# Resident expert weights, the first ffn's results added in memory, and residual adds moved to TensorE and the DMA

**Trace summary.** One profiled execution on the slowest core, in us unless ns is written; L12 is line 12 of the kernel. 1 busy time (PEld: TensorE's weight loads), 2 busy tenths in 40 slices (PEclk: granted clock), 3 DMA queues, 4 the chain that ended last, 5 costly groups with the idle time before them and its releaser, 6 DMA issues. The chain is left out here.

```text
span 1239.1 us, 25318 instructions
## 1 busy us (share of the span) xinstructions
PE 1023.7 (83%) x6868; PEld 811.1 (65%) x6869; DVE 809.6 (65%) x3466; ACT 637.9 (51%) x1861; POOL 886.1 (72%) x921
## 2 busy tenths in 40 slices
PE   6679999999999999999878899958888885588840
PEld 3457777777777777777667677737776774466630
DVE  3677777887777788777657634448888865143323
ACT  2267677777777777767741143335565553122210
POOL 0688899888889998888627635514887887477770
PEclk9699999999999999999985599979999997699975
DMA  5100111011111109990026233332443211399979
GB/s 179 35 21 18 53 53 43 9 51 52 51 52 51 52 11 419 417 405 7 1 93 188 68 101 107 92 114 68 123 121 89 53 24 24 88 235 241 231 137 388
DMA packets 94188, 141.39 MB, mean 114 GB/s; under 512 B 26080, under 2 KB 75800, under 8 KB 89900
## 3 DMA queue, kind: packets, MB, share of 16 engines
q1 hardware_dynamic: 62556, 115.13, 27.3%
q0 software_dynamic: 31568, 25.51, 10.2%
HBM read 59.21 MB, written 90.48 MB: 121 GB/s over the span
## 5 line engine op out<-in xcount | busy, mean ns | idle before, releaser
L556 ACT ACTIVATE pr<-sm,nmax 125x125 f32<-125x125 f32 (+1 forms) x512 | 224.6, 443 | 8.5 <-DVE nmax L704 8.2
L823 POOL TENSOR_TENSOR pr<-pr,rinv 125x250 f32<-125x250 f32 (+1 forms) x256 | 203.1, 814 | 16.7 <-DVE rinv L711 16.7
L811 POOL TENSOR_TENSOR rot<-rot,cst 128x500 f32<-128x500 f32 x128 | 149.3, 1166 | 58.2 <-DVE rot L722 56.5
L1869 POOL DMA_INDIRECT xe<-c_xr,c_rowi x128 | 155.6, 1216 | 40.6 <-issue 37.3
L704 DVE CUSTOM_DVE_ANT_0 sm<-Sp,cst 125x125 f32<-125x125 f32 (+1 forms) x512 | 150.0, 349 | 30.5 <-issue 28.7
L563 ACT COPY prT<-PT 125x750 f32<-125x750 f32 x128 | 100.7, 786 | 130.9 <-PE PT L417 130.9
L417 PEld LDWEIGHTS PT<-cst,pr 125*125 125x125 f32 x768 | 93.8, 188 | 52.0 <-issue 51.3
L417 PE MATMUL PT<-cst,pr 125*125 125x125 f32 x768 | 117.0, 289 | 9.3 <-POOL pr L823 9.1
L408 PE MATMUL Sp<-kT,qT 64*125 64x125 f32 (+1 forms) x1024 | 117.7, 349 | 0.3 <-DVE nmax L704 0.3
L446 PE MATMUL Pj<-wo,oT 128*125 128x256 f32 x768 | 101.9, 282 | 1.4 <-DVE oT L689 1.4
L446 PEld LDWEIGHTS Pj<-wo,oT 128*125 128x125 f32 x768 | 98.2, 186 | 5.6 <-DVE oT L689 1.6
(11 more groups left out here) (280 smaller groups left out, 2465.4 us busy)
## 6 DMA issues: line engine op xcount, KB each, us to landing
xs<-wraw SPq DMA_DIRECT2D x32, 1024.0 KB, 23.2
xe<-wraw SPq DMA_DIRECT2D x16, 530.0 KB, 5.2
ffn_x<-xe SPq DMA_DIRECT2D x32, 265.0 KB, 4.2
ffn_wgu<-in_L_ffn_w_gate_up_dram SPq DMA_DIRECT2D x32, 256.0 KB, 4.0
xin<-in_x_dram SPq DMA_DIRECT2D x16, 500.0 KB, 4.1
b_xg<-xs SPq DMA_DIRECT2D x39, 128.5 KB, 2.0
acc<-wraw SPq DMA_DIRECT2D x9, 512.0 KB, 7.3
b_w<-in_L_ffn_W_dram SPq DMA_DIRECT2D x16, 256.0 KB, 5.4
```

The source lines that it names most:

```text
L556: e = act.activation(pr[:, t % 2, hd, c], sm[:, t % 2, hd, c], ACT.Exp, bias=nmax[:, t % 2, it, hd:hd + 1], scale=-1.0, accum_out=sums[:, ...
L811: pool.tensor_tensor(turned, turned, cst[:, C_SIN:C_SIN + N].unsqueeze(1).broadcast_to([128, 2, N]), ALU.mult).then_inc(rot_set, 1)
L823: e = pool.tensor_tensor(part, part, rinv[:, t % 2, :, it:it + 1].broadcast_to([HT, 2, HT * (it + 1)]), ALU.mult)
L1869: pool.indirect_dma_start(xe[:, :], bass.IndirectOffsetOnAxis(ap=rowi[:, q, it, c:c + 1], axis=0), xr[:, q, it, :], None, bounds_check=E * ...
```

**Old kernel.**

| what | value |
|---|---|
| time before, median of 3 | 1239.29 us |
| the profiled execution's own time | 1240.99 us |
| span in the profile | 1239.1 us |
| busy: TensorE, VectorE, ScalarE, GpSimd | 1023.7, 809.6, 637.9, 886.1 us |
| KB of one load: rows of an expert, gate and up weights, down weights | 265, 256, 128 |
| `ys` to SBUF, and `h` to `out` | 16 loads and 16 stores of 250 KB |
| mean busy share of the DMA engines, 880 to 910 us (`attention1`) and 1090 to 1120 us (`ffn1`) | 0.44 and 1.03 |
| TensorE, VectorE, ScalarE, GpSimd busy in 880 to 910 us | 25.40, 25.86, 17.07, 24.34 us |

**Reference program.**

```python
h = tok(x, W, b, alpha)                              # 512 -> 64 frequencies -> 256
h = h + attn0(layernorm(h), w_q, w_kv, w_out)        # 16 heads of 64, rotary, causal
h = h + ffn0(layernorm(h), Wg, bg, W1, b1, W2, b2)   # 8 experts, one for each token, gelu
h = h + attn1(layernorm(h), Wq, Wk, Wv, Wo, Wd, bd, out_scale)
h = h + ffn1(layernorm(h), gate_w, w_gate_up, w_down, shared_w_gate_up, shared_w_down)

def attn1(x, ...):            # one head; only later tokens are looked at
    scores = (x Wq^T)(x Wk^T)^T / 16
    decay = sigmoid(x Wd^T + bd)                     # one number a token
    weights = exp(log(decay + 1e-8) * max(dist - 1, 0)) * (dist > 0)
    return ((scores * weights) (x Wv^T)) Wo^T * out_scale

def ffn1(x, ...):             # 32 experts, 4 for each token, at most 256 tokens an expert
    p, e = top_k(softmax(x gate_w^T), 4);  p = p / sum(p)
    routed = sum over the 4 of p * (silu(x_g) * x_u) w_down[e]
    shared = (silu(x s_g) * x s_u) shared_w_down
    return routed + shared
```

**Patch.**

- `ffn0`: `h` is first stored to `ys`, and the scatter of the results adds to it. `attention1` fetches the rows straight into `h`, with no add.
- Fetches, the store to `ys` and the store to `out` are each two transfers, of 120 and of 5 partitions.
- `attention1`: the shared part's product is accumulated on TensorE with `h` times the identity, and ScalarE copies the sum to `h`. Before, VectorE added it.
- `attention1`: the power -1/2 of the variances was one operation on GpSimd; it is now a logarithm and an exponential on ScalarE.
- The weights of all 32 experts have their own place in SBUF; four experts' are loaded in each of the steps 0 to 7 of `attention1`. `ffn1` loads rows alone. The buffers for `acc` at the end share the place of the weights. TensorE's loop over the experts is written out.

```diff
+PARTS = [slice(0, 120), slice(120, HT)]
+def fetch_rows(sp, g, ys, b):
+    if b > 1:
+        sp.wait_ge(g.y_in[b % 2], 32 * (b // 2))
+    for part in PARTS:
+        sp.dma_start(h_rows(g, b, part), dram_rows(ys, b, part)).then_inc(g.y_in[b % 2], 16)
-def load_weights1(sp, g, w, e, r, arrived):
+def load_weights1(sp, g, w, e):
...
+            for b in range(B):                      # sync engine, ffn0
+                for part in PARTS:
+                    sp.dma_start(dram_rows(ys, b, part), h_rows(g, b, part)).then_inc(h_kept, 16)
...
                 pool.indirect_dma_start(ys[:, :], bass.IndirectOffsetOnAxis(ap=ydest[:, n:n + 1], axis=0),
-                                        yo[:, r, :], None, bounds_check=YROWS - 1, oob_is_err=False).then_inc(y_out[r], 16)
+                                        yo[:, r, :], None, bounds_check=YROWS - 1, oob_is_err=False,
+                                        compute_op=ALU.add).then_inc(y_out[r], 16)
+            pool.wait_ge(h_kept, 32 * B)
...
                 if k == 0:                          # sync engine, attention1
                     sp.wait_ge(sems_cleared, 1)
-                    for e in range(RING1):
-                        load_weights1(sp, g, w, e, e, g.ffn1_sems[f"w_in{e}"])
-                if not isinstance(k, int) or k + 5 < B:
-                    sp.wait_ge(y_added, k + 4)
-                    fetch_rows(sp, g, ys, k + 5, 1 - s.par)
+                if k + 5 < B:
+                    fetch_rows(sp, g, ys, k + 5)
                 if s.gone:
                     sp.wait_ge(sh_added, k - 1)
-                    sp.dma_start(rows_of(out, k - 2, 1), ...
+                    for part in PARTS:
+                        sp.dma_start(dram_rows(out, k - 2, part), h_rows(g, k - 2, part)).then_inc(
+                            g.ffn1_sems["base_out"], 16)
+                if 0 <= k < 8:
+                    for e in range(4 * k, 4 * k + 4):
+                        load_weights1(sp, g, w, e)
...
                     for it in range(2):             # TensorE, attention1
+                        b = k - 1
+                        pe.matmul(pG[0:HT, D * it:D * it + D], ident[0:HT, 0:HT],
+                                  h[:, D * (2 * b + it):D * (2 * b + it) + D], start=True, stop=False)
                         mm = pe.matmul(pG[0:HT, D * it:D * it + D], a[:, HT * it:HT * it + HT], swd[:, :],
-                                       start=True, stop=True)
+                                       start=False, stop=True)
...
+            def power(s):                           # ScalarE; removed from GpSimd
...
+                act.activation(logs[:, at, :], rstd[:, at, :], ACT.Ln).then_inc(log_set, 1)
+                act.wait_ge(log_set, s.k + 4)
+                act.activation(rstd[:, at, :], logs[:, at, :], ACT.Exp, scale=-0.5).then_inc(powered, 1)
+                if s.gone:                          # ScalarE, first in the step
+                    act.wait_ge(sdn_full, k - 1)
+                    act.copy(h[:, 2 * D * (k - 2):2 * D * (k - 1)], pG[0:HT, :]).then_inc(sh_added, 1)
...
-            def add_shared(s, k):                   # VectorE
-                dve.wait_ge(sdn_full, k - 1)
-                dve.tensor_tensor(h_tile(k - 2), pG[0:HT, :], h_tile(k - 2), ALU.add).then_inc(sh_added, 1)
...
-                dve.wait_ge(y_in[1 - s.par], 16 * (s.half + 2 + s.par))
-                dve.tensor_tensor(h_tile(b), h_tile(b), yg[:, 1 - s.par, :, :].rearrange("p t d -> p (t d)"), ALU.add).then_inc(y_added, 1)
...
-        odd = sb("odd", [128, HELD, WIDE])
+        odd = wgu[:, 0:2 * HELD, :, :].rearrange("p (a e) c i -> p a (e c i)", a=HELD)
-                sp.wait_ge(dn_full, e - RING + 1)   # sync engine, ffn1
                 load_rows1(sp, g, xe, e, r, x_in[r])
-                load_weights1(sp, g, w, e, r, w_in[r])
...
-            with pe.Fori(0, E // RING - 1) as i:
+            for i in range(E // RING - 1):
-            pool.wait_ge(base_out, 16 * B)
+            pool.wait_ge(base_out, 32 * B)
```

More of the change, by code:

```diff
@@ L119, in root, with h_rows, dram_rows @@
     act.activation(g.rstd[:, at], g.rstd[:, at], ACT.Exp, scale=-0.5).then_inc(g.root_done, 1)
-def fetch_rows(sp, g, ys, b, par):
-    sp.dma_start(g.yg[:, par, :, :], ys[bass.ds(b * N + 1, N), :].rearrange("(t p) d -> p t d", t=2)).then_inc(g.y_in[par], 16)
+PARTS = [slice(0, 120), slice(120, HT)]
+def h_rows(g, b, part):
+    return g.h[part, 2 * D * b:2 * D * b + 2 * D].rearrange("p (t d) -> p t d", t=2)
+def dram_rows(dram, b, part):
+    return dram[b * N + 1:b * N + 1 + N, :].rearrange("(t p) d -> p t d", t=2)[part, :, :]
+def fetch_rows(sp, g, ys, b):
[3 more added lines that the diff above has]
+        sp.dma_start(h_rows(g, b, part), dram_rows(ys, b, part)).then_inc(g.y_in[b % 2], 16)
 def load_rows1(sp, g, xe, e, r, arrived):
     sp.dma_start(g.ffn1_x[:, r, :, :], xe[bass.ds(e * CAP1, CAP1), :].rearrange("(a p) d -> p a d", p=128)).then_inc(arrived, 16)
-def load_weights1(sp, g, w, e, r, arrived):
-    sp.dma_start(g.ffn1_wgu[:, r, :, :], w["L1_ffn_w_gate_up"][bass.ds(e, 1), :, :].rearrange(
-        "e (c p) i -> p (e c) i", p=128)).then_inc(arrived, 16)
-    sp.dma_start(g.ffn1_wdn[:, r, :], w["L1_ffn_w_down"][bass.ds(e, 1), :, :].rearrange("e i d -> (e i) d")).then_inc(arrived, 16)
+def load_weights1(sp, g, w, e):
+    sp.dma_start(g.ffn1_wgu[:, e, :, :], w["L1_ffn_w_gate_up"][e, :, :].rearrange(
+        "(c p) i -> p c i", p=128)).then_inc(g.ffn1_sems[f"w_in{e % RING1}"], 16)
+    sp.dma_start(g.ffn1_wdn[:, e, :], w["L1_ffn_w_down"][e, :, :]).then_inc(g.ffn1_sems[f"w_in{e % RING1}"], 16)
 def within(b):
@@ L865, in ps @@
             return ctx.enter_context(nc.psum_tensor(name, [128, 512], F32))
+        g.wraw = sb("wraw1", [128, 4, DC, D])
+        g.graw = sb("graw", [E1, D])
+        g.wd = sb("wd", [128, DC])
+        g.woT = sb("woT", [128, DC, D])
         h, cst = g.h, g.cst
@@ L900, in stage_ffn0 @@
         W_IN = 16 * (2 * E0 + 2)
-        gate_in, w_in = g.gate_in, sem("b_w_in")
+        gate_in, w_in, h_kept = g.gate_in, sem("b_w_in"), sem("b_h_kept")
         ln_done = sem("b_ln_done")
@@ L1206, in _ @@
                 sp.wait_ge(y_out[r], 16 * (TILES0 // RING))
-            fetch_rows(sp, g, ys, 0, 0)
-            fetch_rows(sp, g, ys, 1, 1)
+            fetch_rows(sp, g, ys, 0)
+            fetch_rows(sp, g, ys, 1)
         @block.tensor
@@ L1407, in stage_attention1 @@
         HELD_ROWS = 4
-        wraw, graw, wd, nbd, oscale, dcst, loaded = (
-            g.wraw, g.graw, g.wd, g.nbd, g.oscale, g.dcst, g.attention1_in)
-        wqk, wvo, gT, yg = g.wqk, g.wvo, g.gT, g.yg
+        nbd, oscale, dcst = g.nbd, g.oscale, g.dcst
+        wqk, wvo, gT = g.wqk, g.wvo, g.gT
         stats = sb("stats", [HT, 2, 2, 6])
@@ L1414, in stage_attention1 @@
         rstd = sb("rstd", [HT, 3, 2])
+        logs = sb("logs", [HT, 3, 2])
         shift = sb("shift", [HT, 2])
@@ L1456, in stage_attention1 @@
         y_in = g.y_in
-        y_added, stat3, mv3, eps3, norm3, negated, shifted = sems("y_added stat3 mv3 eps3 norm3 negated shifted")
-        powered = sem("c_powered")
+        stat3, mv3, eps3, norm3, shifted = sems("stat3 mv3 eps3 norm3 shifted")
+        powered, log_set, paused = sem("c_powered"), sem("c_log_set"), sem("c_paused")
         t3_full, t3_out, g_full, g_out, v_full, v_out = sems("t3_full t3_out g_full g_out v_full v_out")
@@ L1489, in _ @@
         def _(sp):
-            def rows_of(dram, b, first):
-                return dram[bass.ds(b * N + first, N), :].rearrange("(t p) d -> p t d", t=2)
             sp.dma_start(swg[:, :, :], w["L1_ffn_shared_w_gate_up"].rearrange("(c p) i -> p c i", p=128)).then_inc(sw_in, 16)
@@ L1499, in step @@
                     sp.wait_ge(sems_cleared, 1)
-                    for e in range(RING1):
-                        load_weights1(sp, g, w, e, e, g.ffn1_sems[f"w_in{e}"])
-                if not isinstance(k, int) or k + 5 < B:
-                    sp.wait_ge(y_added, k + 4)
-                    fetch_rows(sp, g, ys, k + 5, 1 - s.par)
+                if k + 5 < B:
+                    fetch_rows(sp, g, ys, k + 5)
                 if s.gone:
                     sp.wait_ge(sh_added, k - 1)
-                    sp.dma_start(rows_of(out, k - 2, 1),
-                                 h[:, bass.ds((k - 2) * (2 * D), 2 * D)].rearrange("p (t d) -> p t d", t=2)).then_inc(
-                                     g.ffn1_sems["base_out"], 16)
+                    for part in PARTS:
[4 more added lines that the diff above has]
+                        load_weights1(sp, g, w, e)
             run_steps(sp, step)
@@ L1631, in gate_exponentials @@
                 e.then_inc(e4_set, 1)
+            def power(s):
+                if s.later:
+                    act.wait_ge(eps3, s.k + 4)
+                if s.now:
+                    act.wait_ge(eps4, s.k + 1)
+                other = 2 * ((s.k + 3) % 2)
```

(48 more changed lines are left out.)

**Predicted.** Bounds: two nearly equal loops in the second attention, full DMA engines with GpSimd close behind in the second ffn. Savings of 8 + 6 + 2 = 16 us gave 1223 us, range 1208 to 1234.

**Outcome.** The edit saved 0.99% of the run time.

The changed kernel takes 1229.23 us, the median of four runs (1224.72 to 1230.15), beside 1239.57 us before; the ratio is 0.9901 with a 95% interval of 0.9876 to 0.9925. Four more runs of the same kernel on another occasion gave 1225.82 us beside 1240.84 us, ratio 0.9874 (0.9835 to 0.9913). The times of one kernel wander by some 8 to 10 us. In the eight profiled executions of this study the first row scatter of the routing starts at anything between 648.35 and 655.02 us, though the first stage is the same code in all of them.

What follows compares the result with a forecast made beforehand.

Steps and rivals of the forecast that it cites:

- Two loops of nearly the same length: Second attention: GpSimd's loop 13.4 us and the TensorE, ScalarE, VectorE loop 13.3 us; a step falls 0.5 us, 16 times, 8 us.
- The other add taken off VectorE: Second attention: the removed add of the rows of the first ffn was said to lie beside the VectorE loop.
- The price of the power on ScalarE: Second attention: logarithm and exponential between decay weights and table load on ScalarE, estimated to add 0.45 us a step.
- The 0.3 us that was to come back: Second attention, each step: about 0.3 us regained as the wait on the power and its disturbance of VectorE end.
- the add's 0.60 us: Second attention: the shared add held the next normalization back by 0.60 us a step, to be saved by removing it.
- The second ffn: Loop over experts: without weights on the full DMA engines, from 3.9 to about 3.7 us an expert, 32 x 0.2 = 6 us.
- The 2 us at the start of the second attention: Start of the second attention: the change was to gain perhaps 2 us there.
- The strongest way to the other side: Attention: weights and accumulating scatter delay row fetches and scatters 4 us a step, 32 us, ending near 1255 us; slower given 0.09.

**Why the prediction was right, and where it was not.**

**The outcome and its cause.** The kernel became 10.3 us faster by the medians (15.0 us in a second set of runs) where 16 were forecast. From the first routing scatter to the last scatter of results the traces show 404.26 + 134.20 us for 412.46 + 141.94 us, 15.9 us less. That this meets the forecast so closely is partly luck: the steps of the second attention gave 9.0 us where 8 were forecast, about 2 of them because TensorE's granted clock fell in two steps of the profile before; the second ffn gave 7.7 us for 6; the start of the second attention lost 0.8 us where 2 were to be gained. Two causes carry it, and each was undone alone. In the second attention the step fell from 13.42 us (steps at full clock) to 12.88 us, because the power left GpSimd and the shared part's add left VectorE. In the second ffn the loop lost 7.7 us, because the expert weights no longer pass the DMA engines beside the scatters: with them there again at the old pace 6.2 us came back.

**Two loops of nearly the same length: right.** The prediction said that GpSimd's loop (eight scatters of 1.54 us with their gaps and a power of 1.08 us) and a chain through TensorE, ScalarE and VectorE both took 13.3 to 13.4 us a step. With the power put back on GpSimd alone the step was 13.2 to 13.6 us and the kernel 8.5 us slower than the changed one, 6.6 to 6.9 us of it in this stretch; with the add put back on VectorE alone the step was 13.56 us and the kernel 9.1 us slower. Neither edit shortens the step alone: what one loop is shortened by is lost in the other. The other add taken off VectorE, that of the fetched rows, was not put back alone, but the trace before shows it beside the chain: with it in place VectorE still waited for ScalarE's decay in the same part of the step, 0.42 to 0.83 us in most steps.

**The price of the power on ScalarE: right in its place, too large in size.** It was put at 0.45 us, in the chain ahead of a table load. The load starts 0.81 us after the decay weights before and 1.15 us after, so the price is 0.34 us. With the power moved to the end of ScalarE's step the load is back at 0.81 us and the steps were 12.29 to 12.41 us; they fell by more than the price because a copy on VectorE, told of below, came free as well.

**The 0.3 us that was to come back: wrong.** The step was forecast at 12.85 us and measured 12.88, but one term of it failed, and misses of size cancel (the add's 0.60 us was 0.68, the power's 0.45 was 0.34). The prediction expected about 0.3 us back as VectorE's wait for the power and its disturbance by it end. The wait did end; it was 0.24 to 0.31 us in every second step. On the way to the next normalization VectorE is disturbed more, not less. What holds it there is not the power but the issue of the scatters: a small copy of VectorE, 0.17 us when alone, took 0.49 to 0.51 us in 6 of the 16 sequences before, and 0.54 to 0.60 us in 13 of 16 after, each time until the scatter being issued by GpSimd ended. A cast earlier in the step, held in 15 of 16 sequences before (0.45 to 0.59 us), is free after (0.17 us), but VectorE waits for silu behind it either way. With the power at the end of ScalarE's step the copy comes earlier in that issue and is mostly free again. The step came out near the forecast all the same, because before the change GpSimd's loop of 13.4 us held it, whatever the chain alone took. How long that chain was by itself was not measured; an estimate is 13.56 us, the step with the add back, less 0.34 us for the power that ScalarE did not yet have: 13.2 us.

**The second ffn: right in its mechanism, slightly small.** The loop was to go from 3.9 to 3.7 us an expert, 6 us. It went from 4.00 to 3.75 us (two experts in 8.00 and 7.51 us), 7.7 us over the stretch. GpSimd's issue of two scatters with the gaps in front, 2 x (1.55 + 0.30) = 3.70 us, now nearly fills the 3.75. The gain comes by the landing of the scatters, 5.1 and 5.4 us with the weights beside them and 3.9 and 4.1 without. With the weights loaded there again, at the old pace, the DMA share was back at 1.04 and the stretch at 140.35 us for 134.20. The 1.6 us still missing to the 141.94 us of before were not traced; stretches of the same code differ by up to 2.5 us.

**The 2 us at the start of the second attention: wrong.** From the first routing scatter to the first row scatter it is 199.20 us before and 199.96 after. The separate add is gone, but the last accumulating scatter of the first ffn lands later (the fetches that wait for it start 2.8 us after it started, where it was 2.2 us), and VectorE waited 1.3 us for one fetch. Which of the edits costs this was not tried.

**The strongest way to the other side: it did not happen.** The 12.6 MB of weights and the accumulating scatter might have cost 4 us a step. The weights raised the DMA share in the attention from 0.44 to 0.89, and the steps there are as long as those with a share of 0.15; with the weights moved out of the attention the steps stayed at 12.87 to 12.92 us. The accumulating scatter cost GpSimd 1.56 us for 1.0 us, in a loop where it has room: from the first routing scatter to the last result of the first ffn it is 158.49 us before and 158.16 after.

**What to carry to other kernels.**

Before work is moved off a busy engine, follow the other loops of the same step: here two were equal, and each edit alone would have been lost. Work moved to an engine with spare time still costs time if it is placed ahead of something that the chain waits for; the place in the program order decides, not the share of busy time. Here the loads that shared the DMA engines with a scatter cost through the landing of the scatter, and when they were sent counted as much as how many bytes they carried. A step that stands out from its neighbours in a trace is first read against TensorE's granted clock: three such steps here were slow products at a lower clock.

**What the runs showed of the hardware.**

In the eight profiled executions VectorE's copy of 125 x 8 numbers ahead of the normalization took 0.16 to 0.19 us when GpSimd was not issuing a scatter or was at most 0.55 us into one. Whenever it started 0.57 us or more into the issue of a scatter (most are 1.19 us long) it ended with it, within 0.02 us: 952.75 + 0.60 and 952.16 + 1.19 are both 953.35 in the timeline above. The Trainium skill, "GPSIMD Engine Reference", section "Specifications", says that GpSimd shares its SBUF interfaces with VectorE, with contention for VectorE instructions in a two-port performance mode or with two SBUF inputs. The trace agrees in part: a scatter's issue can hold a VectorE copy for 0.43 us, in its later part alone, and casts likewise, while a product of two SBUF tensors (line 1765 of the changed kernel), started 0.81 us or more into an issue in most steps, took its usual 0.42 us.

Weights loaded late, the same bytes, cost 14.2 to 14.6 us over the loop when the loads of two experts left together with one scatter, and 5.8 to 6.2 us when one wait more spread them out.

TensorE's granted clock fell in single steps of the attention, to 0.50 from 880 to 884 us with the add back on VectorE, and to 0.57 from 944 to 948 us and 0.75 from 1014 to 1018 us in the kernel before, each time after TensorE had stood idle for 2.05 to 2.33 us; other steps with as long an idle time kept 1.00. Such a step took 1.0 to 3.0 us more than its neighbours.
